# First attention of a four-stage block: opening reordered, two steps per unit moved

**Trace summary.** One profiled execution on the slowest core, in us unless ns is written; L12 is line 12 of the kernel. 1 busy time (PEld: TensorE's weight loads), 2 busy tenths in 40 slices (PEclk: granted clock), 3 DMA queues, 4 the chain that ended last, 5 costly groups with the idle time before them and its releaser, 6 DMA issues. The chain is left out here.

```text
span 1556.8 us, 18857 instructions
## 1 busy us (share of the span) xinstructions
PE 1320.9 (85%) x5849; PEld 655.8 (42%) x5850; DVE 811.0 (52%) x1774; ACT 420.0 (27%) x1161; POOL 320.4 (21%) x194
## 2 busy tenths in 40 slices
PE   4477888888788999899998999899996999899950
PEld 1022222222264555455553555455553333477730
DVE  4577868888674156703573156703575451122224
ACT  4201122111033243223342243223343100144420
POOL 3726536656000000000000000000000025232236
PEclk9679999999989999999999999999998998699985
DMA  5000000000060010001000010000004800355647
GB/s 202 0 1 1 1 28 1 1 1 1 1 244 1 1 28 1 2 0 27 0 0 1 0 27 0 1 0 0 0 0 159 324 0 11 124 164 170 166 149 242
DMA packets 44928, 81.02 MB, mean 52 GB/s; under 512 B 21441, under 2 KB 22177, under 8 KB 44338
## 3 DMA queue, kind: packets, MB, share of 16 engines
q1 hardware_dynamic: 34450, 45.50, 8.6%
q0 software_dynamic: 7424, 21.00, 5.1%
q10 hardware_dynamic: 2976, 13.64, 2.2%
HBM read 59.10 MB, written 21.01 MB: 51 GB/s over the span
## 5 line engine op out<-in xcount | busy, mean ns | idle before, releaser
L1151 POOL DMA_INDIRECT table<-ids,slot_of x32 | 30.9, 965 | 897.4 <-DVE slot_of L1362 887.9
L926 PE MATMUL big_ps<-wo_sb,ot 128*128 128x512 f32 x384 | 176.2, 594 | 7.6 <-DVE ot L1040 7.6
L533 DVE TENSOR_TENSOR prod<-ring_ps,v_c 128x1024 f32<-128x1024 f32 x128 | 151.7, 1215 | 43.1 <-PE ring_ps L400 42.8
L917 PE MATMUL big_ps<-ht,wq_sb 128*128 128x512 f32 x384 | 171.4, 592 | 0.0
L883 ACT ACTIVATE probs<-s_ps,npeak 128x128 f32<-128x128 f32 x256 | 91.6, 362 | 270.1 <-PE p_ps L973 233.3
L230 POOL TENSOR_TENSOR prod<-q_p,k_c 128x2048 f32<-128x2048 f32 x32 | 133.4, 4202 | 82.4 <-ACT q_p L287 82.4
L400 PE MATMUL ring_ps<-attn,sel 32*128 32x512 f32 x512 | 100.4, 675 | 47.2 <-DVE prod L533 31.1
L367 PE MATMUL out_ps<-prod,w 64*64 64x512 f32 x1024 | 130.5, 629 | 0.0
L388 PE MATMUL ring_ps<-prod,sel 128*32 128x512 f32 x512 | 72.7, 668 | 34.3 <-POOL prod L230 17.2
L917 PEld LDWEIGHTS big_ps<-ht,wq_sb 128*128 128x128 f32 x384 | 70.1, 190 | 73.9 <-issue 72.8
L926 PEld LDWEIGHTS big_ps<-wo_sb,ot 128*128 128x128 f32 x384 | 68.0, 190 | 72.9 <-issue 65.2
(11 more groups left out here) (193 smaller groups left out, 1811.8 us busy)
## 6 DMA issues: line engine op xcount, KB each, us to landing
wr<-in_w_routed ACTq DMA_DIRECT2D x4, 3072.0 KB, 21.4
y_rows<-y_sb SPq DMA_DIRECT2D x48, 256.0 KB, 2.0
X<-in_x SPq DMA_DIRECT2D x4, 1024.0 KB, 7.3
ht<-in_ctx_t SPq DMA_DIRECT2D x16, 256.0 KB, 4.9
out<-X SPq DMA_DIRECT2D x16, 256.0 KB, 2.8
cond<-in_ctx SPq DMA_DIRECT2D x12, 256.0 KB, 2.9
wq_sb<-in_wq SPq DMA_DIRECT2D x1, 3072.0 KB, 14.7
wo_sb<-in_wo SPq DMA_DIRECT2D x1, 3072.0 KB, 21.7
```

What stands on the lines that cost most here:

```text
L533: V.tensor_tensor(prod[:, m, 2 * k:2 * k + 2], bank("b", u, m, k)[:, :, :].rearrange("p j (w t) -> p j w t", w=4), shifts(v_c[:, u // 4], ...
L917: last = nc.tensor.matmul(ps[:, :], wq_sb[:, c, (a * HC + k) * P:(a * HC + k + 1) * P], ht[:, c, :, 1, :], start=(c == 0), stop=(c == CH - 1))
L926: last = nc.tensor.matmul(ps[:, :], ot[:, a % 2, c, k * P:(k + 1) * P], wo_sb[:, a * HC + c, :], start=(c == 0), stop=(c == HC - 1))
```

**Starting point.**

| | us |
|---|---|
| median of 3 runs | 1569.11 |
| lowest, highest | 1568.35, 1573.99 |
| the profiled execution: time | 1558.55 |
| its span, first to last instruction | 1556.8 |
| first attention in it | 0 to 422.85 |
| mean granted TensorE clock | 0.934 |

**Reference program.**

```python
B, C, T = x.shape                      # 32, 64, 512
H, W = (HEADS, WINDOW)                 # 8, 16
q = _pointwise(Wq, bq, x)              # 64 x 64 over the channels
k = _pointwise(Wk, bk, cond)
v = _pointwise(Wv, bv, cond)
k, v = (jnp.pad(a, ((0, 0), (0, 0), (8, 7))) for a in (k, v))
idx = jnp.arange(T)[:, None] + jnp.arange(W)[None, :]
k_win = k[:, :, idx].reshape(B, H, hd, T, W)
v_win = v[:, :, idx].reshape(B, H, hd, T, W)
dots = jnp.einsum('bhdt,bhdtw->bhtw', qh, k_win) * scale
attn = jax.nn.softmax(dots, axis=-1)
out = jnp.einsum('bhtw,bhdtw->bhdt', attn, v_win)
return _pointwise(Wo, bo, out.reshape(B, C, T))
```

**Modification.** Only `window_attention` changes. Opening: the eight context tiles of group 0 are loaded in four DMAs of two tiles, all on SP and ahead of sel and ident (behind these come the first four tiles of group 1, X's second half and the last four tiles), into the fourth quad of `prod` (`first_cond`); ScalarE issues only biases and gates. TensorE waits at first for w alone, makes k of all pairs, then the queries of unit 0, then v; the dot products of unit 0 wait for k alone, and those of the fourth quad also for the last v product. Group 0 is normalised for the positions of unit 0 on VectorE and for the rest on ScalarE (`normal`); group 1 wholly on ScalarE, in unit 3. In units 0 and 1 VectorE takes six rows of the dot products (four and two), GpSimd two; `sum_up(0)` and `normalise_attn(0)` come one product later on GpSimd. Units 2 to 7: on VectorE the fourth dot product comes behind the first weighted product, and the first of quad 1 ahead of the last maximum; on TensorE the couple (1, 0) comes ahead of the last reductions, the project steps are distributed anew, and one of them stands behind the queries. The ring's order follows.

```diff
+        first_cond = prod[:, QUADS - 1].rearrange("p j w t -> p j (w t)")
-        uses = [((k, 0, i), 0) for i in range(4) for k in "kv"]
-        uses += [(("q", 0), 0), (("d", 0, 0), 0), (("d", 0, 1), 0), (("q", 1), 1)]
+        uses = [(("k", 0, i), 0) for i in range(4)] + [(("q", 0), 0)]
+        uses += [(("v", 0, 0), 0), (("v", 0, 1), 0), (("v", 0, 2), 1), (("v", 0, 3), 1)]
+        uses += [(("d", 0, 0), 1), (("d", 0, 1), 1), (("q", 1), 1)]
...
-                uses += [(("b", w, 0, 0), 0), (("d", v, 0), 0), (("b", w, 0, 1), 1), (("d", v, 1), 2),
-                         (("b", w, 0, 2), 1), (("b", w, 0, 3), 0)]
+                uses += [(("b", w, 0, 0), 0), (("d", v, 0), 0), (("b", w, 0, 1), 1), (("b", w, 0, 2), 0),
+                         (("d", v, 1), 1), (("b", w, 0, 3), 0)]
...
-            for n in range(4, TILES):
-                if n == PAIRS:
...
+            for i in range(4):
+                sp.dma_start(first_cond[:, 2 * i:2 * i + 2, :],
+                             ctx[2 * i:2 * i + 2].rearrange("t p d -> p t d")).then_inc(first_in[i], 16)
+            sp.dma_start(sel[:], sel_in).then_inc(sel_here, 16)
+            sp.dma_start(ident[:], ident_in).then_inc(sel_here, 16)
+            for n in range(4):
+                sp.dma_start(cond[:, n, :], ctx[PAIRS + n]).then_inc(cond_in[n], 16)
...
+                if v == 0 and m == QUADS - 1:
+                    pool.wait_ge(kv_done, 8)
+                n = 2 if v < 2 else 4
+                nc.gpsimd.tensor_tensor(prod[:, m, 8 - n:8], over_shifts(q_p[:, 4 - n:4], n),
+                                        shifts(k_c, 9 - 2 * n, n, v % 4, m), ALU.mult).then_inc(pool_made, 1)
-                    if v == 1 and m == 1:
+                    if v == 1 and m == 2:
                         sum_up(0)
...
+            def normal(t, first):
+                nc.scalar.activation(xn[:, t % PAIRS, first:], X[:, t, first:], ACT.Identity, bias=minus_mean[:, t:t + 1],
+                                     scale=rstd[:, t:t + 1]).then_inc(rest_ready, 1)
...
             for i in range(4):
                 keep("k", 0, i)
+            queries(0)
+            for i in range(4):
                 keep("v", 0, i)
-            queries(0)
+            act.wait_ge(shift_ready, 1)
+            for t in range(PAIRS):
+                normal(t, T4)
...
                     take_dots(v, m)
+                    if v == 3:
+                        if m == 0:
+                            act.wait_ge(shift_ready, 2)
+                            act.wait_ge(q_done, 4)
+                        normal(PAIRS + 2 * m, 0)
+                        normal(PAIRS + 2 * m + 1, 0)
...
-            pe.wait_ge(w_in, 80)
+            pe.wait_ge(w_in, 16)
...
                     spread_attn(u, (0, 0))
-                    project(old, 2, 1, 2)
+                    project(old, 2, 2, 2)
                     reduce_dots(v, 0, 0)
-                    project(old, 2, 3, 1)
+                    project(old, 3, 0, 1)
                     reduce_dots(v, 0, 1)
+                    project(old, 3, 1, 3)
+                    spread_attn(u, (0, 1))
                     reduce_dots(v, 1, 0)
-                    project(old, 3, 0, 2)
-                    spread_attn(u, (0, 1))
                     reduce_dots(v, 1, 1)
-                    project(old, 3, 2, 2)
+                    spread_attn(u, (0, 2))
                     reduce_dots(v, 2, 0)
-                    spread_attn(u, (0, 2))
+                    spread_attn(u, (0, 3))
                     reduce_dots(v, 2, 1)
-                    spread_attn(u, (0, 3))
+                    spread_attn(u, (1, 0))
                     reduce_dots(v, 3, 0)
                     reduce_dots(v, 3, 1)
...
-                project(u, 1, 0, 1)
+                project(u, 1, 0, 2)
                 spread_attn(u, (2, 3), (3, 0))
                 other_keys_values(2, 3)
-                project(u, 1, 1, 1)
+                project(u, 1, 2, 2)
                 spread_attn(u, (3, 1), (3, 2))
                 other_keys_values(3, 1)
-                project(u, 1, 2, 2)
                 project(u, 2, 0, 1)
                 spread_attn(u, (3, 3))
                 if v + 1 < UNITS:
                     queries(v + 1)
+                project(u, 2, 1, 1)
...
+                if v == 0 and m == QUADS - 1:
+                    dve.wait_ge(kv_done, 8)
...
+                if v < 2:
+                    dve.wait_ge(q_ready, 2 * v + 2)
+                    extra = bank("q", v)[:, 1, 0:2 * T4].rearrange("p (j t) -> p j t", j=2)
+                    V.tensor_tensor(prod[:, m, 4:6], over_shifts(extra, 2), shifts(k_c, 1, 2, v % 4, m), ALU.mult)\
+                     .then_inc(made_extra, 1)
...
                     for m in range(3):
                         dot_products(v, m)
-                    weighted(u, 0, 0, 1)
+                    weighted(u, 0, 0)
+                    dot_products(v, 3)
+                    weighted(u, 0, 1)
                     peak_of(v, 1)
-                    dot_products(v, 3)
-                    weighted(u, 0, 2)
+                    weighted(u, 0, 2, 3)
                     peak_of(v, 2)
-                    weighted(u, 0, 3)
                     add_out(old)
+                    weighted(u, 1, 0)
                     peak_of(v, 3)
                     shift(v)
```

More of the change, by code:

```diff
@@ L386, in reduce_dots @@
                 pe.wait_ge(pool_made if odd else made, 4 * v + m + 1)
+                if odd and v < 2:
+                    pe.wait_ge(made_extra, 4 * v + m + 1)
                 for j in range(4):
@@ L416, in _ @@
                 keys_values("k", 0, i)
+            queries(0)
+            for i in range(4):
                 keys_values("v", 0, i)
-            queries(0)
+            pe.wait_ge(sel_here, 32)
             for m in range(QUADS):
@@ L456, in _ @@
                     spread_attn(u, (0, 0))
-                    project(old, 2, 1, 1)
                     spread_attn(u, (0, 1))
@@ L592, in _ @@
                     shift(0)
-                    for m in range(1, QUADS):
-                        dot_products(v, m)
+                    dot_products(v, 1)
+                    dot_products(v, 2)
                     invert(0)
+                    dot_products(v, 3)
                     for m in range(1, QUADS):
                         peak_of(v, m)
+                    shift(v)
+                    dve.wait_ge(kv_ready, 8)
                     weighted(u, 0, 0, 1, 2, 3)
-                    shift(v)
                 elif dots:
@@ L615, in _ @@
                 for m in range(1, QUADS):
-                    weighted(u, m, 0, 1)
+                    if m > 1 or not 2 <= v < UNITS:
+                        weighted(u, m, 0)
+                    weighted(u, m, 1)
                     if dots and m == 2:
```

88 lines of the change are left out of this document (49 added, 39 removed).

**Forecast.** A chain through all engines was taken to bound a unit: GpSimd's two jobs and the projection ahead of the queries. Terms summing to 44.5 us saved took the median from 1569.11 to 1524.6 us, range 1516 to 1537.

**Effect.** Faster: a run takes 3.2% less time than it did.

| | before | after |
|---|---|---|
| median, us | 1568.73 (1568.35 to 1573.99, 4 runs) | 1519.23 (1513.20 to 1527.39, 4 runs) |
| ratio | | 0.968, 95% interval 0.963 to 0.973 |
| profiled execution, us | 1558.55 | 1519.34 |
| its span, mean granted clock | 1556.8, 0.934 | 1517.5, 0.939 |
| first attention ends at | 422.85 | 381.95 |

The change makes the kernel 3.2% faster. Between the two profiled executions all of the saving lies in the first attention, which ends 40.9 us earlier; what follows took the same time in both, to 1.6 us. The medians differ by 49.5, and no profile shows where the other 8.6 lie. The forecast was 1524.6 (1516 to 1537), with 44.5 us saved.

A forecast was written before the change was run, and what follows sets the result against it.

The forecast's parts named there:

- Opening, 7.5: Before unit 0: earlier loads, k first and queries before v start unit 0 at 19.5 us, 7.5 saved.
- Unit 0, 0.3: GpSimd's lighter share saves time, but the first maximum waits about 2 us for ScalarE: 0.3 saved (-1 to 1.5).
- Unit 1, 10.7: Shorter GpSimd products bring the last maximum to 24.2; 10.5 less 2, plus 2.2 from project steps: 10.7 saved (7 to 13).
- Rival (1): Long units keep half clock, ScalarE late in opening: 33 us saved, 1536; chance 0.27 together with the next two rivals.
- Unit 2, 4: Square root 1.0 earlier, shorter TensorE stall, two project steps less behind the slow couple: 4 saved (2 to 5.7).
- Unit 3, 12.5: Eight normalisations (11.2 of VectorE) go to ScalarE, covered there; unit falls to about 46.4: 12.5 saved (9 to 16).
- The title's moves in steady units, 0.1: Earlier fourth dot product and quad 1 product: GpSimd's product and total still set the pace, so worth 0.1.
- Units 4 and 5, 1.9 each: One project step instead of three after couple (3,1),(3,2), queries 1.8 earlier: unit 38.9, 1.9 saved each (0.5 to 2.2).
- Unit 6, 2.1, and the end, 3.6: Unit 6 becomes VectorE's, 42.7, 2.1 saved (1 to 3); unit 7 with the last stretch saves 3.6 (2 to 4.5).
- Rival (2): New bank waits late by 2 us in steady units, units 2 to 7 lose 11: 1535; rivals 1 to 3 together 0.27.
- Rival (3): Title's moves and project steps do nothing, units 4 to 7 save nothing: 1532; rivals 1 to 3 together 0.27.
- Rival (4): TensorE runs at 1.2 GHz in steady units, each 19 longer; with five such units 1620; slower has chance 0.03.

The follow-up runs named there:

- e6: Changed kernel with k and v of each pair in turn and the queries behind them, loads kept; first attention ends at 380.62 us (changed kernel 381.95).
- e11: Changed kernel with unit 2's square root behind its exponentials and group 0's bias additions moved from unit 0 to unit 1; median 1516.36 us, ratio to before 0.967.
- second profile: The changed kernel again, no edit; median 1523.67 us against 1566.19 for before, ratio 0.972; first attention ends at 382.62 us.
- e7: Changed kernel with the second square root behind unit 2's exponentials; total 1508.17 us, first attention ends at 373.16, unit 2 takes 38.84.
- e4: Changed kernel with group 1's eight normalisations back on VectorE in unit 3; unit 3 takes 54.40 us, first attention ends at 386.94.
- e2: Changed kernel with the fourth dot product, quad 1's first weighted product, couple (1,0) and ring order as before in units 2 to 7; 1541.78 us.
- e8: Second trace of the same kernel as e2; 1540.77 us, first attention ends at 390.64.
- e9: Changed kernel with only quad 1's first weighted product and its spreading matmuls back behind the maxima, units 2 to 6; first attention ends at 384.03 us.
- e3: Changed kernel with the two project steps back at their old places, three ahead of the queries; first attention ends at 391.37 us.
- e5: Changed kernel with GpSimd taking four rows of the dot products in units 0 and 1 again; unit 1 takes 63.07 us, first attention ends at 386.54.

**Why the prediction was right, and where it was not.**

The time lay in the range, the sign and the order of the parts were right, and the 44.5 us saved compare with 40.9 in the first profile, 40.2 in the second, and with differences of the medians of 49.5 and 42.5. The step from the profiled execution to the median held only roughly: before's profile lay 10.2 below its median, after's at it (1519.34 against 1519.23). The prediction took that offset as the same in both; the shortfall of some 4 us in the attention and the missing offset cancelled in part, and that the median came within 5.4 of the forecast is to that extent luck.

*Opening, 7.5.* Measured 7.6 and 7.0. First dot product at 19.44 for 19.5. Right as to the sum; what e6 adds is that only the half from the loads lasts beyond unit 0.

*Unit 0, 0.3.* Measured 0.7 in one profile, -0.7 in the other. The first maximum waits for ScalarE as the prediction said (2.28). The eight normalisations took 4.89, so 0.61 each, not the 0.56 I chose; the estimate from the Trainium skill's "ScalarE: Activation LUTs" (0.6 each, from its section What ACT_TABLE_LOAD costs) was closer. Missed was a second stop on the same engine, the bias additions ahead of the queries of unit 1, worth 1.3 (e11).

*Unit 1, 10.7.* Measured 9.4 and 10.1. The small maxima were stretched as walked, and the last maximum came earlier than walked (T+23.2 for 24.2). Up to the couple (3,1),(3,2) the 8.5 walked (10.5 less 2) are there, 8.5 and 8.3. The change also takes this unit's subtraction ahead of unit 0's first weighted products, which its description leaves out; TensorE waits 2.58 for the first of these, where it waited 0.21 before, and no run undoes that. Mis-sized was the term behind the couple, "the two project steps later give 2.2": they gave 0.8 and 1.8. In the first profile half clock now lies on the couple (3,3) and the queries, 2.08 and 1.98 where they took 1.13 and 1.09 before. Rival (1) has this much truth: the unit keeps its half clock (0.71 in both the earlier trace rows).

*Unit 2, 4.* Measured 2.1 and 3.5. "Square root and all behind it 1.0 earlier" held in the second profile (T+24.7 for T+25.7); in the first the unit began at half clock, its last maximum came late, and the root was 0.3 earlier, though its wait fell from 5.17 to 4.04. The stall of 4.45 fell to 2.9. The term that failed in both is "two steps less behind it are 1.8 at full clock, 3.0 at half": behind the couple 1.8 and 2.5 were saved. The half clock lasted on, and the couple (3,3) and the queries, two steps nearer, now lie in it: 2.08 and 1.99 in the first rows of after under e7. Before, they stood behind it (the queries took 1.09):

```profile
154.88 4.92 PE L367 MATMUL out_ps<-prod,w 64*64 64x512 f32 x24
159.73 1.13 PE L400 MATMUL ring_ps<-attn,sel 32*128 32x512 f32 x4
```

The square root in the exponentials' way was the unit's real cost, 5.1 to 6.4 (e7), and the change leaves it there.

*Unit 3, 12.5.* Measured 13.1 and 12.4, and VectorE without normalisations, as foretold. But the account was incomplete: the prediction gave the whole to the normalisations (11.2 of VectorE's time). With all of them back on VectorE the unit is still 5.0 shorter than before (e4), so they are 7.4 to 8.1 in the changed order. The title's product is worth some 4 there (e2, e8, e9), 2.8 of it against the kernel before. The 1.85 each that the prediction reads for VectorE is a mean of unlike ones: 0.45, 4.73 and 0.53.

*The title's moves in steady units, 0.1.* The step that failed is "that alone buys nothing", said of the earlier fourth dot product. At full clock the two moves give 0.5 a unit, and the weighted product of quad 1 none of it (e9, unit 4). From unit 2 on they gave 8.1 to 11.0 us in the changed kernel, part of it in stretches at half clock, 1.7 in unit 3; why the clock fell there without them, and not in the kernel before, is open. The walk priced TensorE's waits by their length alone.

*Units 4 and 5, 1.9 each.* 1.9 in unit 5 in both profiles, in unit 4 1.9 in the second and 0.5 in the first, where a half-clock stretch fell into it. The mechanism, one step instead of three ahead of the queries, is shown by e3 (1.7).

*Unit 6, 2.1, and the end, 3.6.* 2.4 and 2.2; 3.3 and 1.9. Unit 6 is not VectorE's alone, as the prediction had it: TensorE's two steps are 1.2 to 1.4 of it (e3).

Rival (2), waits for the new banks: not seen. In unit 5 TensorE waits 1.79 at the last maximum, 1.41 and 0.19 for weighted products behind it, and nowhere ahead of the last reductions, where the new waits stand. Rival (3) is disproved by e2, e3 and e8. Rival (4), a half clock that feeds itself: not seen in the changed kernel. Its units 5 and 6 have a clock of 1.00 in the first profile, 1.00 and 0.96 in the second; half-clock stretches come singly there.

**What to carry to other kernels.**

Ask of each of TensorE's pauses not only how long it is but what can be put into it: a small product moved ahead of a softmax's maxima was worth nothing in a steady unit at full clock, and 4.5 to 5.2 us in the unit where the pause without it was 3.10 long and came with half clock (e9). A run that undoes one part tells what it is worth in the new order, which may be more than it gained over the old one (e5, and unit 3). Look along the whole queue of an engine that takes over work: ScalarE's normalisations were well hidden in unit 3 and stood in the way in unit 0, and a single square root for a later phase cost 5 to 6 us in front of the exponentials. A step order that brings forward a unit's start gains only what the next waiting engine doesn't hold back; e6 started 3.1 to 3.6 later and ended earlier.

**What the runs showed of the hardware.**

The same program at the same pause went on at different clocks. In unit 4 of the changed kernel TensorE's two rows around the last maxima are, in the first profile:

```profile
209.72 1.14 PE L440 MATMUL ring_ps<-attn,sel 32*128 32x512 f32 x8 [1.78 <-DVE peak L586]
210.79 5.35 PE L399 MATMUL out_ps<-prod,w 64*64 64x512 f32 x32
```

and in the second:

```profile
210.19 1.14 PE L440 MATMUL ring_ps<-attn,sel 32*128 32x512 f32 x8 [1.78 <-DVE peak L586]
211.26 3.66 PE L399 MATMUL out_ps<-prod,w 64*64 64x512 f32 x32
```

The pause is 1.78 in both, and the 32 matmuls take 5.35 or 3.66. So a half-clock stretch after so short a pause is no fixed property of the order, and a unit's length in one profile is good only to 1.5 us. The longer pause of unit 3 without the title's product stood beside half clock in all three traces of the changed kernel without it (e2, e8, e9), and in none of the seven traces with the product and ScalarE's normalisations was there half clock at that place. But both traces of the kernel before have such a pause (2.26) and full clock behind it, so the length of a pause alone doesn't tell.

Spans go with the granted clock: 1517.5 us at a mean clock of 0.939 and 1529.4 at 0.932 are both 1425 us of full clock, and over all ten executions of the changed kernel this product stays between 1422 and 1429 while the span goes from 1510.4 to 1530.5. The second profiled execution ran longer at 1.2 GHz, in good part far behind the change: from 1200 to 1300 and from 1300 to 1400 the granted clock was 0.86 and 0.95 in the first, 0.81 and 0.89 in the second. What made the clocks differ isn't shown.

VectorE's small maxima, with both inputs in SBUF, wait for GpSimd's running multiplication: two of them took 0.75 with GpSimd idle, 3.52 beside products of two rows, 6.32 beside products of four. The Trainium skill's "GPSIMD Engine Reference", section Specifications, tells of contention for VectorE instructions with two SBUF inputs; the trace agrees. It shows the price as the rest of the GpSimd instruction that runs, and not a share of the bandwidth: in unit 1 before, the second maximum ran from 53.04 to 57.19, beside a product from 52.67 to 57.04, where it takes 0.29 alone. The subtraction of e5 (6.15 for 2.29) and one normalisation of e4 (4.74 for 0.54), whose inputs are one tile and two columns of numbers, ended 2.15 and 0.3 after GpSimd's instruction, no later than they would have if they had begun at its end. A maximum with one input in PSUM, in unit 1 before from 50.16 on, took its usual 0.68 beside a product of GpSimd.
